# Probabilities turned in halves of 64 queries, and loads, semaphore clears and small products placed anew, in a transformer block with routed experts

## The chip, the core and the metric

The kernel runs on one core of a Trainium2 chip. TensorE multiplies, VectorE, ScalarE and GpSimd work on elements, and SyncE (SP) and the other engines' queues issue DMAs. The metric is the device time of one execution in microseconds. Float32 data throughout, apart from a few small tables in bfloat16.

## The reference

x is (8, 512, 128). One branch is an attention block over x with a window, the other a gated retention. Cut to what matters:

```python
# branch 1, per batch row of T = 512 tokens: 16 query heads, 4 key/value heads of 64
xn   = layernorm(x)
q, k, v = split(rmsnorm(xn) * attn_norm_w @ qkv_w + qkv_b);  q, k = rope(q), rope(k)
s    = q @ k.T / 8, masked to a causal window of 128;  append attn_sink per head
y    = softmax([s, sink])[..., :-1] @ v @ proj_w + proj_b + xn
# routed experts: 32 experts, the 4 best for every token, hidden width 128
g    = rmsnorm(y) * ffn_norm_w @ gate_w + gate_b;  w = softmax(top4(g))
y    = y + sum_k w[k] * (silu(h @ W_up[e_k][:, 128:]) * (h @ W_up[e_k][:, :128])) @ W_down[e_k]
# branch 2: chunked gated retention over the same xn with Wq, Wk, Wv, Wg, Wgt, Wo, its result added
out  = x + retention(xn) + y
```

## The kernel before

The program is a row of blocks, each a set of instruction streams for the engines: `start`, `gates_and_first`, `attention`, `routing`, `experts`, `retention`. Every block has semaphores of its own. `semaphores` (line 81) takes them, and when the block is over clears each on GpSimd's queue (line 87), lets all engines meet at a barrier (line 88) and gives them back.

`start` normalizes x in four turns of eight tiles of 128 tokens, turns it, writes it to DRAM, and loads all weights. SP's queue carries the rows of x, the tables and four clears of the spare blocks of `slots_x` (line 159, 1024 rows of 512 B each, the source a tile of zeros). ScalarE's queue carries 24 weight DMAs (`weight_loads`, line 277) ahead of its first activation, and behind its last copy the two DMAs of W_up (line 287, 2 MB each). GpSimd adds the bias of the projection to each turn (line 178); the turns two and three wait until the buffer has gone out to `x_biased`.

`gates_and_first` works out the decays of the retention (`gt_own`, `tot_own` and their products) and prepares queries, keys and values of row 0: twelve products (`PREP`), ten of them with a rotary embedding. One such piece goes product (line 373), raw copy on ScalarE (389), swap of neighbouring rows by two DMAs on SP's queue (398), sine on GpSimd (403), cosine on VectorE (411), sum (426). A ring of three buffers holds raw and swapped values.

`attention` has 128 steps: a row (8) by a tile of 128 queries (4) by a group of four heads (4). Step `st` turns the probabilities of its four heads (`transposes`), prepares one of the twelve pieces of the next row if `st % 16 < 12` and there is a next row, does the values of the step before (`values`: two pairs of products on column halves, then the reciprocal sums spread by products with the identity, line 671), one of the small products (projection, turned x2, gate, ranks, with a period of four steps) and the scores of the step three ahead (line 599, on row halves of the array, since a head has 64 rows). A matrix of 128 queries by 256 keys is turned as two of 128 by 128; heads 0 and 1 go to PSUM bank 4, heads 2 and 3 to bank 5. ScalarE copies bank 4 to SBUF (line 823), VectorE bank 5 (line 756). The small products write bank 4 too, when it has been copied. In a step that prepares, they stand ahead of the values; in others behind them. The order of each engine's work is written out by hand; TensorE's loop is:

```python
for st in range(END):
    if st < U: transposes(st)
    if prep_step(st) is not None:
        prepare(prep_step(st)); small_products(st)
    if 1 <= st <= U: values(st - 1)
    if prep_step(st) is None: small_products(st)
    if st + 3 < U: scores(st + 3)
```

GpSimd does sine and sum, keeps x2, and sends each token's row to its four slots by indirect DMAs (line 884, 128 rows each).

`routing` counts blocks, loads W_down (line 959, ScalarE's queue, 4096 rows of 512 B), clears 32 tails of `slots_x` (line 907, sixteen DMAs on ScalarE's queue, sixteen on SP's) and loads xT (965). `experts` loads 160 blocks of 128 tokens (1414), turns them (1439), and multiplies (1447, 1456, 1464). `retention` does branch 2, gathers the experts' rows (1381, GpSimd) and stores each row of the output (1390).

## Time and profile before

| | |
|---|---|
| median of 3 runs | 1246.89 us (1243.91 to 1247.6) |
| profiled execution | 1249.41 us, its span 1247.6 us |
| granted TensorE clock, mean | 0.879 |
| TensorE busy | 1012.6 us, 81% of the span |
| VectorE, ScalarE, GpSimd busy | 788.3, 603.6, 490.4 us |
| blocks, us from the span's start | start to 53.2, gates 55.5 to 85.5, attention 87.9 to 706.2, routing 709.6 to 727.2, experts 728.8 to 900.6, retention 902.9 to 1243.2 |
| DMA | 87.20 MB in 101554 packets |

Busy is the time in which an engine had an instruction under way; DMA issues, clears and waits don't count. A time in square brackets behind an instruction is how long its engine sat idle before it, with what ended that. "xN" is a number of instructions; a matrix product in float32 is recorded as two. Queues have a q behind the engine's name (SPq), weight loads of TensorE stand as PEld.

### The profile page before, as it was taken

How to read it: one execution, taken by the hardware profiler on the slowest of the kernel's cores; microseconds unless marked ns; L12 is line 12 of the kernel's file. 1: busy time of each engine (PE TensorE's matmuls, PEld its weight loads, DVE VectorE, ACT ScalarE, POOL GpSimd, SP SyncE). 2: the span in 40 equal slices, each digit the busy share in tenths (PEclk: the TensorE clock that was granted, in tenths of full speed). 3: DMA queues.
4: the chain of work that ended last, by engine and by line, in shares of the span. 5: the costliest groups of instructions: out<-in, count | busy, mean ns of one | idle time of the engine just before them, and what ended most of it. 6: DMA issues, size and time to landing. Idle time of an engine off the chain costs nothing. (4 is left out here: it accounts for less than half of the span.)

```text
span 1247.6 us, 37040 instructions
## 1 busy us (share of the span) xinstructions
PE 1012.6 (81%) x13555; PEld 740.7 (59%) x13570; DVE 788.3 (63%) x2693; ACT 603.6 (48%) x1964; POOL 490.4 (39%) x479
## 2 busy tenths in 40 slices
PE   2759999999999999999998149999786767666752
PEld 2636766767666676667776038888654555444542
DVE  4567778787787877877786317776553346433644
ACT  3437776777677776777775023333252123212300
POOL 1145357374673837647333300000077777400000
PEclk9589999999999999999999569999987677767755
DMA  9831011011111111112000264444312222100000
GB/s 241 252 110 60 27 54 67 31 65 44 65 60 39 65 35 69 58 44 73 23 19 16 87 201 134 133 135 132 90 47 53 55 58 55 44 10 5 11 12 19
DMA packets 101554, 87.20 MB, mean 70 GB/s; under 512 B 14848, under 2 KB 83072, under 8 KB 101376
## 3 DMA queue, kind: packets, MB, share of 16 engines
q1 hardware_dynamic: 76704, 56.72, 14.6%
q0 software_dynamic: 8192, 16.79, 4.7%
q10 hardware_dynamic: 16480, 11.32, 3.3%
q8 instruction: 111, 1.82, 0.6%
q14 instruction: 67, 0.55, 0.2%
HBM read 34.45 MB, written 29.36 MB: 51 GB/s over the span
## 5 line engine op out<-in xcount | busy, mean ns | idle before, releaser
L800 ACT ACTIVATE prob<-prob,negmx 128x257 f32<-128x257 f32 (+1 forms) x512 | 242.5, 477 | 40.0 <-DVE negmx L699 37.6
L699 DVE CUSTOM_DVE_ANT_0 prob<-ps,window,nsink 128x256 f32<-128x256 f32 (+1 forms) x512 | 196.4, 441 | 0.9 <-PE ps L599 0.9
L884 POOL DMA_INDIRECT slots_x<-h,slot x128 | 126.3, 987 | 170.5 <-DVE slot L746 145.6
L403 POOL TENSOR_TENSOR swapped<-swapped,rope_sin 128x512 f32<-128x512 f32 x80 | 103.2, 1291 | 132.6 <-DMA swapped<-raw 132.1
L1381 POOL DMA_INDIRECT weu<-slots_y,slot_y x64 | 66.7, 1042 | 218.7 <-POOLq L88 199.5
L599 PE MATMUL ps<-qk 64*128 64x256 f32 (+1 forms) x1024 | 133.3, 380 | 6.8 <-PEq L88 6.4
L625 PE MATMUL ps<-ident,prob 128*128 128x128 f32 x896 | 126.4, 281 | 10.8 <-DVE carry L738 10.0
L664 PE MATMUL ps<-probT,v 128*64 128x256 f32 x896 | 125.0, 394 | 2.1 <-DVE yT L781 1.9
L625 PEld LDWEIGHTS ps<-ident,prob 128*128 128x128 f32 x896 | 95.9, 141 | 48.7 <-issue 20.5
L599 PEld LDWEIGHTS ps<-qk 64*128 64x128 f32 x1024 | 84.4, 190 | 30.6 <-issue 16.3
L1109 PE MATMUL ps<-vn,At 32*32 32x8 f32 x4096 | 50.1, 199 | 64.6 <-issue 63.7
L373 PE MATMUL ps<-hTs,wqk 128*128 128x512 f32 x160 | 91.0, 658 | 13.7 <-ACT hTs L502 7.9
L781 DVE TENSOR_TENSOR yT<-ps,yT 128x256 f32<-128x256 f32 x128 | 54.2, 423 | 73.6 <-ACT yT L852 71.4
L800 ACT ACTIVATION_READ_ACCUMULATOR prob<-prob,negmx 128x1 f32 x512 | 97.3, 190 | 0.0
L756 DVE COPY probT<-ps 128x512 f32<-128x512 f32 (+1 forms) x128 | 79.3, 620 | 26.1 <-PE ps L625 24.5
L1502 ACT ACTIVATE xTb<-ps,wn 128x256 f32<-128x256 f32 x80 | 37.8, 474 | 118.7 <-PE ps L1439 118.7
L426 POOL TENSOR_TENSOR qk<-qk,swapped 128x512 f32<-128x512 f32 x70 | 89.6, 1279 | 10.5 <-DVE qk L411 0.9
L1447 PE MATMUL ps<-weu,xTb 128*128 x320 | 91.4, 409 | 0.2 <-ACT xTb L1502 0.2
L1109 PEld LDWEIGHTS ps<-vn,At 32*32 32x32 f32 x4096 | 44.7, 127 | 69.4 <-issue 67.9
L1198 ACT ACTIVATE Dm<-ps 128x512 f32<-128x512 f32 x32 | 18.4, 591 | 135.4 <-PE ps L1090 135.4
L389 ACT ACTIVATE raw<-ps,qkb 128x512 f32<-128x512 f32 x80 | 54.9, 686 | 59.8 <-PE ps L373 53.2
L671 PE MATMUL ps<-ident,rden 128*64 128x128 f32 x1024 | 77.8, 273 | 0.0
(216 smaller groups left out, 1955.0 us busy)
## 6 DMA issues: line engine op xcount, KB each, us to landing
swapped<-raw SPq DMA_DIRECT2D x160, 128.0 KB, 2.1
xblk<-slots_x SPq DMA_DIRECT2D x160, 64.0 KB, 2.0
slots_y<-yblk SPq DMA_DIRECT2D x40, 256.0 KB, 2.2
weu<-in_W_up ACTq DMA_DIRECT2D x2, 2048.0 KB, 15.3
acc<-in_x SPq DMA_DIRECT2D x4, 512.0 KB, 10.4
slots_x<-zero SPq DMA_DIRECT2D x4, 512.0 KB, 6.5
xT_kept<-xT SPq DMA_DIRECT2D x4, 512.0 KB, 4.0
x_biased<-xb SPq DMA_DIRECT2D x4, 512.0 KB, 5.5
```

Of the source, the lines that this page charges most:

```text
L373: mm = pe.matmul(m.ps[:, bank, :], m.wqk[:, n, :], m.hTs[:], start=True, stop=True)
L403: nc.gpsimd.tensor_tensor(m.swapped[:, r % RING, :], m.swapped[:, r % RING, :], m.rope_sin[:], ALU.mult).then_inc(s["sin_ready"], 1)
L426: eng.tensor_tensor(out, out, m.swapped[:, r % RING, :], ALU.add).then_inc(s["roped"], 1)
L599: mm = pe.matmul(S[u % 2][:, n, w0:W], m.qk[row:row + DH, r % 2, ch, qt * P:(qt + 1) * P], keys, start=True, stop=True)
L625: mm = pe.transpose(m.ps[:, bank, c:c + P], m.prob[:, u % 4, j, kt * P:(kt + 1) * P], m.ident[:])
L664: pe.matmul(m.ps[DH * half:DH * half + DH, YP, 0:2 * P], m.v[:, r % 2, qt - 1 + kt, (2 * (g // 2) + half) * DH:(2 * (g // 2) + half + 1) * ...
L699: nc.vector.tensor_tensor_reduce(out=m.prob[:, u % 4, j, 1 + w0:1 + W], in0=S[u % 2][:, j, w0:W], in1=m.window[:, w0:W], scale=-(float(DH) ...
L756: nc.vector.tensor_copy(m.probT[:, st % 2, 2:4, w0:2, :], m.ps[:, PT_B, :].rearrange("p (j k i) -> p j k i", j=2, k=2)[:, :, w0:2, :]).the ...
L800: nc.scalar.activation(m.prob[:, u % 4, j, w0:W + 1], m.prob[:, u % 4, j, 1 + w0:W + 2], ACT.Exp, bias=m.negmx[:, u % 2, j:j + 1], scale=-1.0,
L884: pool.indirect_dma_start(a["slots_x"][:, :], slots, m.h2[:, sent, :], None).then_inc(m.rows_sent, 16)
L1109: mm = pe.matmul(m.ps[C * t:C * t + C, c, P + h * DR:P + (h + 1) * DR], m.At[rows, t, h, :], m.vn[rows, b % 2, t * P + h * DR:t * P + (h + ...
L1447: mm = pe.matmul(m.ps[:, 2 + p % 2, 256 * r:256 * r + 256], m.xTb[:, p % 2, r, :], m.weu[:, :, bass.ds(regs[p][r], DFF)], start=True, stop ...
```

## The change

Six edits:

1. The probabilities are turned in two halves of 64 queries: rows 0 to 63 of the array's left operand to bank 4, rows 64 to 127 to bank 5, each with its own part of the identity. Both banks must have been copied before the first transpose, and both are ready with the last. ScalarE copies the first 64 queries of all four heads, VectorE the others.
2. A small product stands ahead of the values in every step.
3. Semaphores of a block are cleared at the head of the next block's GpSimd stream, and the barrier for them goes. The last block's are not cleared.
4. In `start` SP's queue issues the weights and ScalarE's the tables; the four clears of spare blocks move from SP's queue to GpSimd's, one behind each bias.
5. W_up is loaded in eight parts from SP's queue in steps 0 to 7 of attention. W_down is loaded from GpSimd's queue, behind the clears of semaphores. The experts' first load also waits for the sent rows.
6. In `gates_and_first` the products and vector operations of the decays move behind more of the twelve pieces.

```diff
-def semaphores(nc, names):
-    with ExitStack() as ctx:
-        s = {n: ctx.enter_context(nc.semaphore(n)) for n in names.split()}
-        yield s
-        for q in s.values():
-            nc.gpsimd.sem_clear(q)
-        nc.all_engine_barrier()
+def semaphores(nc, m, names):
+    own = ExitStack()
+    s = {n: own.enter_context(nc.semaphore(f"{n}_of_{len(m.names)}")) for n in names.split()}
+    yield s
+    m.before_stack.close()
+    m["before_stack"], m["before_sems"] = own, list(s.values())
+
+def clear_before(nc, m):
+    for q in m.before_sems:
+        nc.gpsimd.sem_clear(q)
...
@@ start, SP
-            for name in TABLES[1:]:
-                sp.dma_start(m[name][:], a[name]).then_inc(m.tables_loaded, 16)
...
-            for b in range(TURNS):
-                sp.dma_start(a["slots_x"][E * REGION + (SPARE + b * rest) * P:E * REGION + (SPARE + (b + 1) * rest) * P, :].rearrange("(r p) n -> p r n", p=P),
-                             bc(m.zero[:, None, :], [P, rest, D])).then_inc(m.slots_cleared, 16)
+            for src, dst in weight_loads(m, a):
+                sp.dma_start(dst, src, allow_slow_non_contiguous=True).then_inc(m.weights_loaded, 16)
@@ start, GpSimd, behind each bias
+                pool.dma_start(a["slots_x"][E * REGION + (SPARE + b * rest) * P:E * REGION + (SPARE + (b + 1) * rest) * P, :].rearrange("(r p) n -> p r n", p=P),
+                               bc(m.zero[:, None, :], [P, rest, D])).then_inc(m.slots_cleared, 16)
@@ start, ScalarE
-            for dst, src in ((dst, src) for src, dst in weight_loads(m, a)):
-                act.dma_start(dst, src, allow_slow_non_contiguous=True).then_inc(m.weights_loaded, 16)
+            for name in TABLES[1:]:
+                act.dma_start(m[name][:], a[name]).then_inc(m.tables_loaded, 16)
...
-            for half in range(2):
-                rows = slice(half * (E // 2), (half + 1) * (E // 2))
-                act.dma_start(m.weu[:, half, :]...).then_inc(m.up_loaded, 16)
@@ gates_and_first, VectorE (TensorE and ScalarE likewise)
-                first(0)
+                for k in range(4):
+                    first(k)
                 dve.wait_ge(s["g_ready"], 1)
                 nc.vector.tensor_tensor(m.gt_own[:], ...)
-                first(1)
-                first(2)
+                for k in range(4, 7):
+                    first(k)
@@ attention, TensorE
                         small_read(u - 1)
+                        if u >= 1:
+                            pe.wait_ge(s["PTs_a"], u)
+                            pe.wait_ge(s["PTs_b"], u)
                         for j in range(HG):
-                            bank, done, read = ((PT_A, "PT_a", "PTs_a"), (PT_B, "PT_b", "PTs_b"))[j // 2]
...
+                            pe.wait_ge(s["exp_done"], HG * u + j + 1)
                             for kt in range(1 if qt == 0 else 0, 2):
-                                c = 256 * (j % 2) + P * kt
-                                mm = pe.transpose(m.ps[:, bank, c:c + P], m.prob[:, u % 4, j, kt * P:(kt + 1) * P], m.ident[:])
-                            if j % 2 == 1:
-                                mm.then_inc(s[done], 1)
+                                for half in range(2):
+                                    rows = slice(DH * half, DH * half + DH)
+                                    c = (2 * j + kt) * DH
+                                    mm = pe.transpose(m.ps[:, PT_A + half, c:c + DH], m.prob[rows, u % 4, j, kt * P:(kt + 1) * P], m.ident[rows, rows])
+                                    if j == HG - 1 and kt == 1:
+                                        mm.then_inc(s[("PT_a", "PT_b")[half]], 1)
...
                             prepare(prep_step(st))
-                            small_products(st)
+                        small_products(st)
                         if 1 <= st <= U:
                             values(st - 1)
-                        if prep_step(st) is None:
-                            small_products(st)
@@ attention, VectorE (ScalarE likewise with PT_A and 0:DH)
-                            nc.vector.tensor_copy(m.probT[:, st % 2, 2:4, w0:2, :],
-                                                  m.ps[:, PT_B, :].rearrange("p (j k i) -> p j k i", j=2, k=2)[:, :, w0:2, :]).then_inc(s["PTs_b"], 1)
+                            nc.vector.tensor_copy(m.probT[:, st % 2, :, w0:2, DH:],
+                                                  m.ps[:, PT_B, :].rearrange("p (j k i) -> p j k i", j=HG, k=2)[:, :, w0:2, :]).then_inc(s["PTs_b"], 1)
@@ attention, SP, behind a step's swap
+                        if st < 8:
+                            half, e0 = st % 2, st // 2 * (E // 4)
+                            sp.dma_start(m.weu[:, half, e0 * DFF:(e0 + E // 4) * DFF]..., a["W_up"][e0:e0 + E // 4, ...]).then_inc(m.up_loaded, 16)
@@ routing
-            act.dma_start(m.wed[:].rearrange("p (e f) -> p e f", f=D), a["W_down"].rearrange("e p f -> p e f")).then_inc(m.down_loaded, 16)
...
+        @block.gpsimd
+        def _(pool):
+            clear_before(nc, m)
+            pool.dma_start(m.wed[:].rearrange("p (e f) -> p e f", f=D), a["W_down"].rearrange("e p f -> p e f")).then_inc(m.down_loaded, 16)
@@ experts, SP
+                sp.wait_ge(m.rows_sent, 16 * NT * TOPK)
```

`clear_before(nc, m)` also stands at the head of GpSimd's stream in `gates_and_first`, `attention`, `retention` and `experts`.

## Rows read from the trace of the kernel before

**Rows 1.** Table of stretches: time, busy time and count by engine, clock, DMA.

```profile
core 0: us, PE busy (x) PEld busy (x) DVE busy (x) ACT busy (x) POOL busy (x), PEclk, DMA share, GB/s
...
87.90:706.20 618.30, 577.56 (x4708) 409.78 (x4708) 464.77 (x1848) 427.37 (x1518) 330.38 (x332) 0.98 0.14 48
706.20:709.60 3.40, 0.00 (x0) 0.00 (x0) 0.00 (x0) 0.00 (x0) 0.00 (x0) 0.50 0.00 0
```

**Rows 2.** Line 87, the semaphore clears: duration, first and last start.

```profile
L87 POOLq EVENT_SEMAPHORE_RANGE_CLEAR  x182: 44/44/48, 53.4 to 1246.9; - x182
```

**Rows 3.** Timeline of the start: start, duration, instruction, idle before it.

```profile
16.86 0.30 ACT L247 ACTIVATE ln<-meanvar,eps_f 128x8 f32<-128x8 f32 x1 [14.83 <-issue]
...
26.15 2.41 POOL L178 TENSOR_TENSOR xb<-xs,projb 128x1024 f32<-128x1024 f32 x1 [25.20 <-DVE xs L201]
...
42.54 2.38 POOL L178 TENSOR_TENSOR xb<-xs,projb 128x1024 f32<-128x1024 f32 x1 [2.76 <-DMA x_biased<-xb]
...
45.06 7.88 ACTq L287 DMA_DIRECT2D weu<-in_W_up  x2
```

**Rows 4.** Timeline of the gates: first raw copy and first sine.

```profile
58.28 0.69 ACT L389 ACTIVATE raw<-ps,qkb 128x512 f32<-128x512 f32 x1 [0.34 <-PE ps L373]
...
64.91 1.27 POOL L403 TENSOR_TENSOR swapped<-swapped,rope_sin 128x512 f32<-128x512 f32 x1 [19.98 <-DMA swapped<-raw]
```

**Rows 5.** The page's costliest groups: busy us, mean ns of one, idle before.

```profile
L884 POOL DMA_INDIRECT slots_x<-h,slot x128 | 126.3, 987 | 170.5 <-DVE slot L746 145.6
...
L625 PEld LDWEIGHTS ps<-ident,prob 128*128 128x128 f32 x896 | 95.9, 141 | 48.7 <-issue 20.5
L599 PEld LDWEIGHTS ps<-qk 64*128 64x128 f32 x1024 | 84.4, 190 | 30.6 <-issue 16.3
```

**Rows 6.** TensorE's groups by line and form: the gates' narrow products.

```profile
L489 PE MATMUL ps<-gt_own,upto 128*32 128x64 f32 x64 | 1.1, 221 | 0.0
```

**Rows 7.** Timeline of one attention step that prepares a piece.

```profile
404.65 1.13 PE L373 MATMUL ps<-hTs,wqk 128*128 128x512 f32 x2 [0.38 <-DVE qk L411]
...
406.83 1.14 PE L599 MATMUL ps<-qk 64*128 64x256 f32 x8
...
407.90 1.09 PE L625 MATMUL ps<-ident,prob 128*128 128x128 f32 x8
...
408.28 0.74 DVE L411 SCALAR_TENSOR_TENSOR qk<-ps,qkb,rope_cos 128x512 f32<-128x512 f32 x1
...
409.07 0.30 PEld L373 LDWEIGHTS ps<-hTs,wqk 128*128 128x128 f32 x2 [0.32 <-DVE qk L411]
```

**Rows 8.** Timeline of a row's last step and of the next row's first.

```profile
385.94 1.09 PE L625 MATMUL ps<-ident,prob 128*128 128x128 f32 x8
...
386.68 0.56 ACT L823 COPY probT<-ps 128x512 f32<-128x512 f32 x1
...
386.96 1.08 PE L664 MATMUL ps<-probT,v 128*64 128x256 f32 x8
...
388.78 0.27 ACT L844 COPY x2Ts<-ps 128x128 f32<-128x128 f32 x1 [1.54 <-PE ps L647]
...
391.17 0.41 PE L650 MATMUL ps<-gatew,x2Ts 128*128 128x32 f32 x2 [0.33 <-ACT probT L823]
```

**Rows 9.** Timeline from attention's end to the experts' first product.

```profile
710.79 9.95 SPq L907 DMA_DIRECT2D slots_x<-zero  x16
...
712.35 12.48 ACTq L907 DMA_DIRECT2D slots_x<-zero  x16
...
734.25 1.11 PE L1439 MATMUL ps<-ident,xblk 128*128 128x128 f32 x4 [18.83 <-DMA xblk<-slots_x]
```

**Rows 10.** Timeline of the end: the last DMA issue.

```profile
1242.62 0.37 SPq L1390 DMA_DIRECT2D out<-acc  x1
```

**Rows 11.** The page's DMA issues: count, KB each, us to landing.

```profile
swapped<-raw SPq DMA_DIRECT2D x160, 128.0 KB, 2.1
...
slots_y<-yblk SPq DMA_DIRECT2D x40, 256.0 KB, 2.2
```

More of the change, by code:

```diff
@@ L138, in start @@
              "biased xn_T h_T xT_ready hT_ready z_done xT_out_0 xT_out_1 biased_out folded")
-    with semaphores(nc, names) as s, nc.Block() as block:
+    with semaphores(nc, m, names) as s, nc.Block() as block:
         @block.sync
@@ L439, in bank @@
         return 4 + k % BANKS
-    with semaphores(nc, names) as s:
+    with semaphores(nc, m, names) as s:
         with nc.Block() as block:
@@ L465, in _ @@
                                         bc(m.tile_of_8[:, None, :, None], [P, TB, P // HR, NC]), ALU.mult).then_inc(s["tot_ready"], 1)
-                for k in range(3, NP + 1):
+                for k in range(7, NP + 1):
                     first(k)
@@ L483, in _ @@
                 mm.then_inc(s["sum_done"], 1)
-                products(3)
+                for k in range(3, 6):
+                    products(k)
                 pe.wait_ge(s["own_ready"], 1)
@@ L490, in _ @@
                 mm.then_inc(s["in_done"], 1)
-                products(4)
+                for k in range(6, 9):
+                    products(k)
                 pe.wait_ge(s["tot_ready"], 1)
                 pe.matmul(m.ps[:, 3, 0:NT * NC], m.head_rows[:], m.tot_own[:].rearrange("p q t c -> p (q t c)"), start=True, stop=True).then_inc(s["tot_done"], 1)
-                for k in range(5, NP):
+                for k in range(9, NP):
                     products(k)
@@ L511, in _ @@
                 act.activation(m.e_out[:], m.ps[:, 0, :], ACT.Exp).then_inc(s["exps"], 1)
-                raw(4)
+                for k in range(4, 7):
+                    raw(k)
                 act.wait_ge(s["in_done"], 1)
                 act.activation(m.e_in[:].rearrange("p b n -> p (b n)"), m.ps[:, 2, :], ACT.Exp).then_inc(s["exps"], 1)
-                raw(5)
+                for k in range(7, 10):
+                    raw(k)
                 act.wait_ge(s["tot_done"], 1)
                 act.activation(m.decay[:], m.ps[:, 3, 0:NT * NC], ACT.Exp).then_inc(s["exps"], 1)
-                for k in range(6, NP):
+                for k in range(10, NP):
                     raw(k)
@@ L898, in routing @@
     names = "n_ready fills_ready nblk_ready cum_ready first_ready delta_ready turned cum_copied ended_ready block_done off_sum tail_ready blk_ready sub_ready exp_ready gsum_ready grec_ready weights_ready"
-    with semaphores(nc, names) as s, nc.Block() as block:
+    with semaphores(nc, m, names) as s, nc.Block() as block:
         def clear_tails(eng, engine, e0):
@@ L984, in retention @@
     ARG_B = (4, 6, 5, 7)
-    with semaphores(nc, names) as s, nc.Block() as block:
+    with semaphores(nc, m, names) as s, nc.Block() as block:
         def turns():
@@ L1376, in _ @@
         def _(pool):
+            clear_before(nc, m)
             for n in range(B):
@@ L1399, in experts @@
     PAIRS = NBLK // 2
-    with semaphores(nc, names) as s:
+    with semaphores(nc, m, names) as s:
         def two(ap, n):
@@ L1494, in _ @@
                     down(p)
+            @block.gpsimd
+            def _(pool):
+                clear_before(nc, m)
             @block.scalar
```

28 lines of the change are left out of this document (14 added, 14 removed).

## The prediction, made before the changed kernel was run

> **What bounds the kernel now.** I read the table of stretches first, with its cuts at the ends of the six blocks. It shows 618.3 us of attention with TensorE busy for 577.56 of them at a granted clock of 0.98, and between the blocks stretches in which no engine is busy [rows 1]. So attention is near TensorE's bound, and every block pays for its end. The line of the semaphore clears comes next: 182 clears of 44 ns, all on GpSimd's queue, from 53.4 us to the last at 1246.9 [rows 2]. Then I read the timelines of the places that the diff touches: the start, where ScalarE's first activation waited 14.83 us and nothing else released it than its own queue of weight DMAs [rows 3]; the gates, where GpSimd's first product of the rotary sine waited 19.98 us for the swapped rows [rows 4]; one middle step and one last step of attention's rows [rows 7, 8]; and the turn into the experts, where TensorE sat 18.83 us until its blocks landed [rows 9]. The chain that ended last runs through TensorE and small waits over the whole span, so a gain counts only where it shortens the last wait of a stage.
>
> **Semaphores cleared by the next block.** The idle stretch behind attention is 3.4 us with 43 clears in it [rows 1]; clears that stand 0.071 us apart give 43 x 0.071 = 3.05, and 0.24 is left for the barrier. All 182 then cost 182 x 0.071 = 12.9 us, and six barriers 6 x 0.24 = 1.4, together 14.3. After the change five groups of clears run on GpSimd at the head of the next block, while the other engines go. What hides them: GpSimd's first work there is the sine at 64.91 [rows 4], its first work in attention comes 9 us in, and the gathers of retention have slack. Without that cover a block would pay at most its own 1.5 to 3.1 us. The sixth group goes altogether; but the end must still wait for the output's DMA, issued at 1242.62 [rows 10], which as the DMAs of half its size lands some 2.2 us later [rows 11], at about 1244.9; the span ended at 1247.6, and with the last steps 2.3 are saved. By place: start 2.1, gates 2.2, attention 3.3, routing 1.5, experts 2.1, end 2.3, together 13.5.
>
> **Start.** The 24 weight DMAs leave ScalarE's queue for SP's, and 16 table DMAs of about 0.5 us each come to ScalarE: its first activation moves from 16.86 [rows 3] to about 11. SP's queue reaches the weights only behind its four loads of rows, at 8.6 instead of 0.8, but issues no tables and clears first: I let them land near 28.5. GpSimd's bias waits for them; it began at 26.15 [rows 3]. Behind each of its four biases of 2.4 us GpSimd now issues one clear of 1024 rows of 512 B, at a price d that the trace does not show for a plain DMA. The nearest row is the indirect DMA of 128 rows, 0.987 us [rows 5]. Low bound: one DMA costs one such issue, d = 0.99. High bound: the price goes by rows, d = 8 x 0.99 = 7.9. GpSimd then ends at 28.5 + 9.6 + 4d, and the biases two and three also wait for the DMA out (the last of them 2.76 us, to 42.54 [rows 3]), which lets the block end no earlier than about 47.5. Before, it ended at 53.2, because ScalarE's W_up issues ran 7.88 us from 45.06 [rows 3]; these are gone from here. So d = 0.99 gives -5.7, d = 3.8 nothing, d = 7.9 +16.5. I take d = 3, a third of the way, since a plain DMA has no addresses to read: 50.6, that is -2.6. Queued behind a slow issue are the next bias, the centring two turns on, and the block's end. The Trainium skill ("DMA: Bandwidth & Descriptors", the section on the anatomy of a DMA from gpsimd) puts such a DMA at about 2 us plus its bytes at 436 GB/s, with nothing for each row; by that the start gives about -5.
>
> **Gates.** The swapped rows were late by W_up's traffic: the sine could begin at 64.91, 19.98 after GpSimd's last work [rows 4], where such DMAs land in 2.1 us [rows 11]. The first raw values are there at 58.97 (58.28 and 0.69 [rows 4]); with two issues of about 0.5 and a landing of 2.1 the sine would begin near 62.2. The loop behind runs at 1.9 us a piece and ends 18 to 20 after. Against the 2.7 stands that the 2.3 us product on VectorE that had filled this wait now lies inside the loop. I take -2.5 (0 to -4.5).
>
> **W_up** comes in eight pieces of 0.5 MB on SP's queue in attention's steps 0 to 7, behind each step's swapped rows; 1.8 us of traffic each at 290 GB/s. It delays the next step's swapped rows by at most that, against a ring of three and two steps (some 8 us) of slack. I cost it at nothing; without that cover it is 8 x 1.8 = 14.
>
> **Attention, the transposes.** Eight transposes of 128 columns took 1.09 us, 0.109 apart [rows 7]. Now they are sixteen of half the array, with 64 moving columns each. If the two halves run together, the phase is 8 x 0.055 = 0.45; if they run one after another or the load of 128 columns limits, it stays at 0.87 or so. For the first speaks that the weight load of a transpose takes 141 ns where the same 128 columns of the score products take 190 [rows 5], so the load is not what spaces them; that the 64 narrow products of the gates took 1.1 us together [rows 6], four at a time; and that eight score products of 256 columns, on the same two row halves, take 1.14 us where two of 512 columns on the whole array take 1.13 [rows 7]: in turn the eight would take twice that. I take 0.45. The Trainium skill ("TensorE: Matmul & The Clock Gate", LDWEIGHTS) says that a load goes by its columns and not by its rows, 128/1.2 = 107 ns; sixteen half loads would then fill at least what eight whole ones did: by it the phase stays at 0.86.
>
> Where 0.43 us a step shows: (a) 84 steps (twelve of each of seven rows) prepare the next row, and their length is a loop: product at 404.65, the raw copy, two exponentials, the copy of y, VectorE's cosine at 408.28, product again at 409.07, which waited 0.32 for that cosine, with the transposes (407.90) beside it [rows 7]. There the saving is off the path. It counts in three of a row's twelve: the first (0.6, see b), the ninth (0.33), the twelfth (0.15), so -1.1. (b) The last four steps of a row prepare nothing and are TensorE's. There the small product now stands before the values, so it must wait for ScalarE's copy of the probabilities. In the step at 385.94 the copy ran 386.68 to 387.24 and the values had begun at 386.96 [rows 8]. Now TensorE ends its turns at 386.5 and waits to 387.2: +0.7 of wait, -0.43 to -0.5 of turning. Over four steps I get +0.43. In return the turned x2 comes early: ScalarE waited 1.54 for it and its backlog held the gate product of the next row's first step by 0.33 [rows 8]; that is the 0.6 in (a). A row gives -1.1 + 0.43 = -0.66, seven rows -4.6, and the last row, all of kind (b), +0.3. Sum -4.3, between -17 (0.15 a step more in the 84, if small stalls fall too) and 0 with fast halves.
>
> **Routing and into the experts.** W_down moves to GpSimd, behind 43 clears (3.1 us, so at the old time plus its price D) and with 4096 rows: D = 0.99 at least, 32 x 0.99 = 31.6 at most; at the share taken for d it is 9.9. ScalarE's tail clears waited till 712.35 and took 12.48, SP's 9.95 from 710.79 [rows 9]. Freed, ScalarE's should take the 9.95 of SP's. The stretch from attention's end to the experts' first product was 734.25 - 706.2 = 28.0 [rows 1, 9]. Now 1.5 to the first tail, 10 for sixteen, 2.1 for the loads of xT, 0.7 to the end, 4.8 to landed blocks and 2 for the last tails: about 21.2. Six MB at 320 GB/s take as long. So -6.8, of which 4.8 are the barriers above, if D stays under 12 (W_down's own 6.2 us behind it) to 18 (if it flows while it is issued). At D = 31.6 the first product comes at 36 to 40, that is +8 to +12. The added wait for the rows sent stands on SP, and those landed before attention's end.
>
> **The sum.** Barriers -13.5, start -2.6, gates -2.5, attention -4.3, routing -2.0: -24.9, against the profiled run of 1249.41 (span 1247.6), which is 2.5 above the median of 1246.89 that I predict from: 1222, and with a little for what I do not see, 1223.
>
> **Rivals.** (1) The halves gain nothing, because each needs a load of 128 columns of its own and loads don't overlap. For it: the phase's spacing of 0.109 [rows 7] may as well be that of such a load; against it the short loads and the narrow products [rows 5, 6]. The rule of the Trainium skill named above gives this case. Then 44 steps of kind (b) (28, and the last row's 16) lose 0.43 and the three of kind (a) their gain, up to +19, and +27 with all of that: I take +20, about 1243. (2) GpSimd's plain DMAs cost by rows: d = 7.9 and D = 31.6. For it: 128 rows cost 0.987 [rows 5] and nothing shows how much of that is fixed. The start gives +16.5 for -2.6, the experts +8 for -6.8: -24.9 + 19.1 + 14.8 = +9, about 1256, slower. It decides from d = 3.8 and D = 12 to 18 on, and takes the whole gain at about 0.85 of the way between the bounds. With (1) too it is 1275. (3) Only the barriers: moved loads and halves bring nothing and cost nothing, -13.5, about 1233. (4) The halves also shorten the 84 steps, because VectorE's copy of its half comes 0.43 earlier: 84 x 0.15 = 12.6 more, about 1210.
>
> **Chances.** Forecast 0.37, (3) 0.15, (4) 0.08, (1) 0.20, (2) 0.20 with (1) in some of it. From no change a measurement can tell about 0.3%, 3.7 us. Of (1) a half is faster, of (2) a tenth, the rest slower or even. Faster 0.70, same 0.12, slower 0.18. The range from 1208 to 1253 leaves out most of (2) and little else. The likeliest case's own range is 1214 to 1234.
>
> **What would show it.** Right: no idle stretch over 0.5 us between blocks; sixteen loads in the phase of turning, pairs a few ns apart, phase under 0.7 us; last steps of a row about as long as before, with an idle of 0.6 before the small product; the bias's clears under 3.5 us apart from their bias; the experts' first product 21 us behind attention. Wrong: turning still 0.9 or longer; GpSimd silent for tens of us before W_down lands; sine products in steps 1 to 8 late, with score products waiting for them.

## The result, and the profile after

| | before | changed | ratio, 95% |
|---|---|---|---|
| median | 1246.89 us | 1237.16 us (1231.6 to 1240.0, 5 runs) | 0.9923 (0.99 to 0.9946) |
| profiled execution, its span | 1247.6 | 1236.4 | |

Forecast was 1223 with a range from 1208 to 1253. The time fell, by 9.7 us and not by 24. Here are the two profiled executions cut at the same work in both:

| from, to | before | changed | difference | forecast |
|---|---|---|---|---|
| start to gates' first copy | 55.50 | 49.31 | -6.2 | -4.7 |
| to attention's first VectorE work | 32.46 | 31.71 | -0.8 | -4.7 |
| to routing's first VectorE work | 621.68 | 619.31 | -2.4 | -7.6 |
| to the experts' first product | 24.61 | 24.84 | +0.2 | -3.5 |
| to retention's first product | 168.7 | 166.1 | -2.6 | -2.1 |
| to the last DMA issue | 339.7 | 342.4 | +2.8 | 0 |
| to the end | 5.0 | 2.7 | -2.3 | -2.3 |
| sum | 1247.6 | 1236.4 | -11.2 | -24.9 |

Four of the seven are off by more than 2 us: gates, attention, the turn into the experts, and retention, which the change does not touch but for its clears. The table of stretches of the changed kernel (time, busy time and count of each engine, granted clock, DMA share, GB/s), to hold against [rows 1]:

```profile
core 0: us, PE busy (x) PEld busy (x) DVE busy (x) ACT busy (x) POOL busy (x), PEclk, DMA share, GB/s
...
81.00:700.10 619.10, 528.63 (x5604) 386.11 (x5604) 460.43 (x1848) 433.48 (x1518) 330.25 (x332) 0.98 0.16 55
```

TensorE was busy 577.56 us in attention and is now 528.63. Those 49 us are 0.38 in each of 128 steps, which is what the halves were to save. The stretch, without its barrier, is as long as before, 619.10 for 618.30. What was freed became idle. The clears, to [rows 2]:

```profile
L92 POOLq EVENT_SEMAPHORE_RANGE_CLEAR  x131: 44/44/48, 49.3 to 893.0; - x131
```

131 are left, the last block's 51 are gone. Timeline of the start, to [rows 3] (start, duration, instruction, idle before it):

```profile
9.05 0.30 ACT L249 ACTIVATE ln<-meanvar,eps_f 128x8 f32<-128x8 f32 x1 [7.02 <-DVE ones_bf L210]
...
23.85 2.33 POOL L176 TENSOR_TENSOR xb<-xs,projb 128x1024 f32<-128x1024 f32 x1 [22.90 <-DMA wo<-in_Wo]
26.13 1.08 POOL L179 DMA_DIRECT2D slots_x<-zero  x1
...
37.17 1.26 POOL L179 DMA_DIRECT2D slots_x<-zero  x1
...
49.31 0.62 ACT L506 COPY hTs<-h 128x512 f32<-128x512 f32 x1 [8.71 <-PEq L143]
```

ScalarE begins at 9.05 instead of 16.86, the weights are there at 23.85, earlier than I had them, and a clear of 1024 rows costs GpSimd 0.89 to 1.26 us. What ends the block is not in this timeline. At a block's end each engine's queue has a DRAIN, and the next block begins when all are over. In the changed kernel GpSimd's and SP's are (duration in ns, start in us):

```profile
L143 POOLq DRAIN  x1: 6826/6826/6826, 42.2 to 42.2; - x1
L143 SPq DRAIN  x1: 7/7/7, 47.2 to 47.2; - x1
```

GpSimd's ends at 49.06, 0.2 us after its last clear, issued at 44.10, has landed (48.84), and 1.9 us after SP's, the next to last. Timeline of the gates, to [rows 4]:

```profile
55.52 1.26 POOL L404 TENSOR_TENSOR swapped<-swapped,rope_sin 128x512 f32<-128x512 f32 x1 [10.53 <-DMA swapped<-raw]
...
62.66 2.28 DVE L461 TENSOR_TENSOR gt_own<-gt,chunk 128x2048 f32<-128x2048 f32 x1
...
71.87 4.22 POOL L404 TENSOR_TENSOR swapped<-swapped,rope_sin 128x512 f32<-128x512 f32 x3 [4.12 <-DMA swapped<-raw]
```

The first sine comes 6.2 us after the stage's first copy instead of 9.4, and then the loop is longer by nearly as much: VectorE's long product stands in it, and GpSimd later waits 4.12 us for rows.

The page's costliest groups (busy us, mean ns of one, idle before), to [rows 5]:

```profile
L634 PEld LDWEIGHTS ps<-ident,prob 64*128 64x128 f32 x1792 | 74.5, 139 | 24.6 <-DVE carry L745 16.9
...
L634 PE MATMUL ps<-ident,prob 64*128 64x64 f32 x1792 | 78.0, 224 | 9.3 <-DVE carry L745 9.1
```

Turning cost 126.4 us of TensorE before and costs 78.0. One step that prepares a piece, to [rows 7]:

```profile
344.42 0.66 PE L634 MATMUL ps<-ident,prob 64*128 64x64 f32 x16
344.58 0.74 DVE L412 SCALAR_TENSOR_TENSOR qk<-ps,qkb,rope_cos 128x512 f32<-128x512 f32 x1
...
345.38 1.12 PE L374 MATMUL ps<-hTs,wqk 128*128 128x512 f32 x2 [0.30 <-DVE qk L412]
```

Sixteen half turns take 0.66 us where eight whole ones took 1.09, and then TensorE waits 0.30 for the cosine of the step before: 0.96 from the first turn to the product, hardly less than before. And the step with the projection near the end of a row (the fourteenth of sixteen), with the step behind it. In the kernel before, ScalarE copies y while the projection runs, and the next copy of probabilities begins 0.69 behind the first turn of its step (382.59), when the first bank is ready:

```profile
379.96 2.05 PE L643 MATMUL ps<-projw,yT 128*128 128x128 f32 x16
...
380.89 0.35 ACT L852 COPY yT<-ps 128x256 f32<-128x256 f32 x1
...
383.28 0.58 ACT L823 COPY probT<-ps 128x512 f32<-128x512 f32 x1 [0.54 <-PE ps L625]
```

The same two steps in the changed kernel:

```profile
368.58 0.66 PE L634 MATMUL ps<-ident,prob 64*128 64x64 f32 x16
369.27 0.59 ACT L830 COPY probT<-ps 128x512 f32<-128x512 f32 x1 [0.18 <-PE ps L634]
...
369.91 2.05 PE L652 MATMUL ps<-projw,yT 128*128 128x128 f32 x16 [0.67 <-ACT probT L830]
371.89 1.08 PE L673 MATMUL ps<-probT,v 128*64 128x256 f32 x8
...
373.45 0.37 ACT L859 COPY yT<-ps 128x256 f32<-128x256 f32 x1 [1.79 <-PE ps L680]
...
373.89 0.67 PE L634 MATMUL ps<-ident,prob 64*128 64x64 f32 x16
...
375.23 0.58 ACT L830 COPY probT<-ps 128x512 f32<-128x512 f32 x1
...
375.86 0.19 PE L647 MATMUL ps<-chosen,before_bf 128*128 128x32 bf16 x1 [1.31 <-ACT probT L830]
```

TensorE waits 0.67 for the copy, the projection takes 2 us ahead of the values, so ScalarE gets y 1.79 us late, does its exponentials late, and copies the next step's probabilities at 375.23, though they had been turned at 374.56. TensorE waits 1.31 for that. The turn into the experts and the end, to [rows 9, 10]:

```profile
701.48 10.71 SPq L919 DMA_DIRECT2D slots_x<-zero  x16
703.02 9.38 ACTq L919 DMA_DIRECT2D slots_x<-zero  x16
703.85 1.74 POOL L981 DMA_DIRECT2D wed<-in_W_down  x1 [5.73 <-issue]
712.43 2.81 ACTq L976 DMA_DIRECT2D xT<-xT_kept  x4
720.26 5.99 SPq L1431 DMA_DIRECT2D xblk<-slots_x  x10
...
725.17 1.11 PE L1457 MATMUL ps<-ident,xblk 128*128 128x128 f32 x4 [18.27 <-DMA xblk<-slots_x]
...
1233.69 0.37 SPq L1407 DMA_DIRECT2D out<-acc  x1
```

ScalarE's tail clears are done 12.1 us behind routing's first work (700.33) for 15.2 before, the queues are free early, and yet SP sends for the blocks 19.9 us behind it, as before (19.8).

How the tails (the last rows of the experts' regions) landed is in the DMA issues of two windows, 700.0 to 705.55 and 705.6 to 712.42 (KB each, median us from issue to landing):

```profile
wed<-in_W_down POOLq DMA_DIRECT2D x1, 2048.0 KB, 12.8
slots_x<-zero SPq DMA_DIRECT2D x8, 64.0 KB, 1.6
slots_x<-zero ACTq DMA_DIRECT2D x5, 64.0 KB, 1.8
```

```profile
slots_x<-zero ACTq DMA_DIRECT2D x11, 64.0 KB, 7.6
slots_x<-zero SPq DMA_DIRECT2D x8, 64.0 KB, 7.4
```

The thirteen tail clears that were issued up to 705.5 landed in 1.6 to 1.8 us. The nineteen behind them took 7.4 to 7.6: they landed from 713.7 on, beside and behind W_down, which landed at 716.66, and the last at 719.73. SP's wait for the tails ends there, and its first block is sent for 0.5 us later.

### The profile page after: what moved, and what is told of

Its sections match the earlier page's. It is cut to its first block and busy times, and to the rows that moved or that the text cites. A ratio compares the mean times of both kernels' runs of the same rounds, so it can differ in the third digit from the quotient of the medians.

```text
span 1236.4 us, 38713 instructions
## 1 busy us (share of the span) xinstructions
PE 965.5 (78%) x14451; PEld 715.5 (58%) x14466; DVE 784.4 (63%) x2693; ACT 609.8 (49%) x1963; POOL 494.6 (40%) x484
## 5 line engine op out<-in xcount | busy, mean ns | idle before, releaser
L634 PEld LDWEIGHTS ps<-ident,prob 64*128 64x128 f32 x1792 | 74.5, 139 | 24.6 <-DVE carry L745 16.9
L763 DVE COPY probT<-ps 128x512 f32<-128x512 f32 (+1 forms) x128 | 79.1, 618 | 12.3 <-PE ps L634 10.0
L634 PE MATMUL ps<-ident,prob 64*128 64x64 f32 x1792 | 78.0, 224 | 9.3 <-DVE carry L745 9.1
```

Of the source, the lines that this page charges most:

```text
L634: mm = pe.transpose(m.ps[:, PT_A + half, c:c + DH], m.prob[rows, u % 4, j, kt * P:(kt + 1) * P], m.ident[rows, rows])
L763: nc.vector.tensor_copy(m.probT[:, st % 2, :, w0:2, DH:], m.ps[:, PT_B, :].rearrange("p (j k i) -> p j k i", j=HG, k=2)[:, :, w0:2, :]).th ...
```

## The experiments

Twelve experiments beside the two kernels, each with its median, the ratio to the kernel before on the same chip, and in the last column the time from attention's first VectorE work to routing's first:

| kernel | median | ratio, 95% | attention |
|---|---|---|---|
| before | 1246.89 | | 621.7 |
| changed | 1237.16 | 0.9923 (0.99 to 0.9946) | 619.3 |
| e1 values first | 1215.56 | 0.9734 (0.9704 to 0.9764) | 599.5 |
| e2 whole turns | 1246.55 | 0.9995 (0.9974 to 1.0015) | 630.8 |
| e5 before, halves only | 1233.93 | 0.988 (0.9853 to 0.9907) | 605.2 |
| e6 before, clears only | 1241.0 | 0.9936 (0.9912 to 0.996) | |
| e9 projection behind | 1226.37 | 0.9812 (0.9779 to 0.9846) | 608.4 |
| e3 decays early | 1233.31 | 0.9887 (0.9842 to 0.9933) | |
| e4 W_down first | 1233.98 | 0.9882 (0.984 to 0.9924) | |
| e11 xT late | 1236.49 | 0.99 (0.9871 to 0.9928) | |
| e7 values and cosine first | 1188.99 | 0.9522 (0.949 to 0.9553) | 568.9 |
| e10 e7 with whole turns | 1213.52 | 0.9719 (0.9692 to 0.9746) | 597.7 |
| e12 before, cosine first | 1227.23 | 0.9825 (0.9795 to 0.9854) | 600.7 |
| e8 all five | 1185.13 | 0.9495 (0.9471 to 0.9518) | |

Stages are compared in one profiled execution of each kernel. In the four kernels whose attention has the same instructions (changed, e3, e4, e11) it took 618.7 to 620.6, so I read nothing into less than 2 us there. Steps are measured from the first turn of one to the first turn of the next.

**e1, values first.** The changed kernel with the old place of the small product:

```diff
                             prepare(prep_step(st))
-                        small_products(st)
+                            small_products(st)
                         if 1 <= st <= U:
                             values(st - 1)
+                        if prep_step(st) is None:
+                            small_products(st)
```

> The changed kernel, with the small product behind the values again in the steps that prepare nothing. Theory A (the halves save TensorE 0.43 us a step, but a preparing step is set by the loop product, raw, exponentials, copy of y, cosine, so the saving shows only in steps that prepare nothing, and there the wait of the small product for ScalarE's copy, 0.67 us, takes it back): the steps at the end of a row fall by 0.4 to 0.9 each, attention by 8 to 14 us, the time to 1224 to 1230. Rival B (the preparing steps lost something too through the new order): attention falls by over 20, to under 1217. Rival C (the order costs nothing; ScalarE or VectorE set these steps as well): no change, 1235 to 1239.

Attention fell by 19.8 us, between A and B; the median fell by 21.6 to 1215.56, which is inside B's range. Each of a row's last four steps fell by 0.6 to 0.7, and the next row's first step grew by 0.75, so a row fell by 1.9 in the mean; the last row, of sixteen such steps, fell by 6.3. Of the other preparing steps only the seventh, ninth and eleventh moved, in some rows and both ways (-0.9 to +0.8), for a reason that no run shows. So it is A's mechanism, with a size that A had too small. The timeline of the step of the projection and the next in this kernel:

```profile
361.22 0.68 PE L634 MATMUL ps<-ident,prob 64*128 64x64 f32 x16
...
361.83 1.08 PE L673 MATMUL ps<-probT,v 128*64 128x256 f32 x8
...
363.28 2.05 PE L652 MATMUL ps<-projw,yT 128*128 128x128 f32 x16
364.24 0.35 ACT L861 COPY yT<-ps 128x256 f32<-128x256 f32 x1
...
365.81 0.67 PE L634 MATMUL ps<-ident,prob 64*128 64x64 f32 x16
...
366.50 0.59 ACT L832 COPY probT<-ps 128x512 f32<-128x512 f32 x1 [0.40 <-PE ps L634]
```

The values begin 0.61 behind the first turn, ScalarE copies y beside the projection, and the next copy of probabilities follows its turn at once. From turn to turn it is 4.59 where the changed kernel has 5.31.

**e9, projection behind.** Which of the small products costs?

```diff
+                        late = prep_step(st) is None and small(st)[1] == 0
+                        if not late:
-                        small_products(st)
+                            small_products(st)
                         if 1 <= st <= U:
                             values(st - 1)
+                        if late:
+                            small_products(st)
```

> The changed kernel, where only the projection (one step in four) goes behind the values again in steps that prepare nothing; the turned x2, the gate and the ranks stay ahead. Theory A2 (the projection's 2 us ahead of the values hold back y, behind it ScalarE's exponentials, and behind these the next step's copy; the short products cost 0.2 us each): some two thirds of what values first gave, -13 us against the changed kernel's 1237, about 1224. Rival (each of the four small products costs alike through its wait for ScalarE's copy, 0.67 us): a third, -7, about 1230.

Attention 10.9 us shorter than the changed kernel, of the 19.8 of e1; the median fell by 10.8. The projection, one step in four, makes 55%; the other three together 45%. It lies between the two expectations, nearer to A2. In a row the fourteenth step, the one of the projection, fell by 0.74 and the one behind it by 0.57; the thirteenth and the sixteenth did not move.

**e2 and e5, the halves by themselves.** e2 takes the changed kernel's `transposes` and its two copies back to whole turns, in substance as below. e5 puts the half turns and their copies, and nothing else, into the kernel before.

```diff
-                                for half in range(2):
-                                    rows = slice(DH * half, DH * half + DH)
-                                    mm = pe.transpose(m.ps[:, PT_A + half, c:c + DH], m.prob[rows, u % 4, j, kt * P:(kt + 1) * P], m.ident[rows, rows])
+                                mm = pe.transpose(m.ps[:, bank, c:c + P], m.prob[:, u % 4, j, kt * P:(kt + 1) * P], m.ident[:])
```

> The changed kernel with the probabilities turned whole again, 128 by 128, all else as changed. Theory A: only the 44 steps that prepare nothing get longer, by 0.43 each, and a few of the others by 0.1: +18 to +26, 1255 to 1263, thus slower than the kernel before. Rival B (the halves gain nothing anywhere, and the small net gain is all from the rest): 1235 to 1240. Rival C (the halves gain in all 128 steps and something else takes it): +45 to +55.

> The kernel before with the half turns alone (small products, clears and loads as before). Theory A: steps that prepare nothing fall by 0.43 each (44 of them, -19), others by about 0.1 (-8): 1218 to 1230. Rival B (TensorE is not what sets those steps either): within 3 us of the kernel before. Rival C (all 128 steps fall by 0.43): -55, about 1192.

Attention's stretches by the table of each:

```profile
79.49:710.25 630.76, 578.45 (x4708) 409.67 (x4708) 466.92 (x1849) 432.23 (x1518) 329.92 (x332) 0.98 0.16 54
```

```profile
87.64:692.87 605.23, 531.32 (x5604) 386.71 (x5604) 460.85 (x1849) 427.21 (x1519) 330.47 (x332) 0.98 0.14 49
```

The first fence is e2, the second e5. Halves are worth 630.8 - 619.3 = 11.5 us behind the new order and 621.7 - 605.2 = 16.5 behind the old, for 46 to 50 us of TensorE (577.6 to 531.3, and 578.5 to 528.6). For e5 A expected 1218 to 1230 and got 1233.93, so it missed too: three of a row's last four steps fell by about 0.5, but the fifteenth did not fall, the others gave 0.4 a row where A had some 1.1, and the last row gave 4.4 where sixteen times 0.43 are 6.9. For e2 A expected +18 to +26 over the changed kernel's median and got +9.4. With whole turns the first bank is ready halfway and ScalarE's copy begins there, so the second half of the turning hides most of the small product's wait for it: 0.24 is left where the changed kernel has 0.67. In that order a row's last four steps differ by about 0.1 or less, and none by 0.43. So halves and new order work against each other: the order costs 12.4 with whole turns (630.8 against 621.7 less 3.3 for its barrier; 11.9 against e6, which has no barrier) and 19.8 with halves.

**e6, clears only.** The kernel before with `semaphores` and `clear_before` of the change, nothing moved.

```diff
-        yield s
-        for q in s.values():
-            nc.gpsimd.sem_clear(q)
-        nc.all_engine_barrier()
+    yield s
+    m.before_stack.close()
+    m["before_stack"], m["before_sems"] = own, list(s.values())
```

> The kernel before with the semaphores cleared by the next block alone, no barrier for them. Theory A: 14.3 us of clears and barriers, of which the end keeps 1.5 for the output's DMA and the turn into the experts gives nothing where the DMA rings set it: -9 to -12, 1235 to 1238. Rival B (the block's own end already waits for DMAs and for GpSimd, so that clears were hidden): -3 or less. If it is -10 and the whole change is -9.6, everything else in the change sums to nothing.

The median fell by 6.7 us, between the two. In its profile the start gives -3.1, gates nothing, attention -2.8, the turn +0.5, the experts -1.7, the end -2.3, together 9.4 of the 14.3 us; retention took 4.0 more, which is within its spread (below). In gates the barrier's 2.2 are swallowed: W_up's traffic, still there, sets the first sine, which comes 1.1 us later behind the first copy than before. At the turn SP sends for the first block 1.4 us earlier than before (18.4 behind routing's first work for 19.8), but xT's 2 MB are then still on their way, and the first product comes 6.7 us behind that issue where it had come 4.8.

**e3, decays early.** The changed kernel with the three streams of `gates_and_first` in their old order.

```diff
-                for k in range(4):
-                    first(k)
+                first(0)
                 dve.wait_ge(s["g_ready"], 1)
                 nc.vector.tensor_tensor(m.gt_own[:], ...)
-                for k in range(4, 7):
-                    first(k)
+                first(1)
+                first(2)
```

> The changed kernel with the products and vector operations of the decays in gates_and_first at their old places. Theory: the 2.3 us product of VectorE stood in the wait for the first swapped rows and now stands inside the loop, where the sine then waits for its rows: the stage from its first copy to attention's first work falls from 31.7 to 27 or 28, the whole by 3 to 4.5. Rival (the loop of nineteen pieces sets the stage in both orders): within 1 us in that stage.

```profile
47.69 0.62 ACT L503 COPY hTs<-h 128x512 f32<-128x512 f32 x1 [7.19 <-PEq L143]
...
51.89 2.28 DVE L460 TENSOR_TENSOR gt_own<-gt,chunk 128x2048 f32<-128x2048 f32 x1
...
76.68 0.39 DVE L712 COPY prob<-nsink 128x4 f32<-128x4 f32 x4 [0.59 <-PEq L442]
```

The long product runs while the first rows are swapped, and the stage takes 76.68 - 47.69 = 29.0 for 31.7. The eight kernels with the new order of this stage had 30.7 to 31.9 from copy to attention, the two with the old order and the changed loads 29.0 and 29.6 (e8). The step is shown, at 2 to 2.7 us; the 27 to 28 that I had expected was a little too good.

**e4 and e11, the turn into the experts.** e4 puts W_down's DMA ahead of the clears, e11 moves the 2 MB of xT from routing into the experts' ScalarE stream, at pairs 8, 12, 16 and 20.

```diff
-            clear_before(nc, m)
             pool.dma_start(m.wed[:]..., a["W_down"]...).then_inc(m.down_loaded, 16)
+            clear_before(nc, m)
```

> The changed kernel with GpSimd's DMA of W_down ahead of the 43 clears of semaphores. Theory: from attention's end to the experts' first product the DMA rings set the time, and they ran at 105 to 250 GB/s in the first 8 us because W_down came behind the clears: with it at the front the stretch falls from 24.8 to about 22, -3 in the whole. Rival (the sixteen tail clears of each queue at 0.6 us set it): no change in the stretch.

> The changed kernel, with the 2 MB of xT loaded during the experts and not in front of them. Theory (the rings set the turn into the experts, 6.3 MB at 320 GB/s): the stretch from routing's first copy to the experts' first product falls from 25.6 by 4 to 6. Rival (the tail clears' issues, 0.6 us each, or the wait for W_down set it): by 1 or less. What the experts lose through the loads beside their own is under 1 us in either case.

The issue of the blocks and the first product, first e4 (routing's first work at 698.41), then e11 (700.54):

```profile
717.04 6.76 SPq L1431 DMA_DIRECT2D xblk<-slots_x  x12
...
722.69 1.12 PE L1457 MATMUL ps<-ident,xblk 128*128 128x128 f32 x4 [18.51 <-DMA xblk<-slots_x]
```

```profile
720.27 5.68 SPq L1428 DMA_DIRECT2D xblk<-slots_x  x10
...
723.75 1.11 PE L1454 MATMUL ps<-ident,xblk 128*128 128x128 f32 x4 [16.64 <-DMA xblk<-slots_x]
```

e4: the blocks are sent for 18.6 us behind routing's first work instead of 19.9, but take 5.7 to land for 4.9, since xT now runs beside them: 24.3 for 24.8, -0.6. e11: they are sent for at 19.7, since the tails don't land sooner, and land in 3.5: -1.6. Both miss the 3 and the 4 to 6 that I had expected. Seven kernels with an unchanged turn had 24.8 to 25.6, so e4's gain is small beside that spread; its median's 3.2 below the changed kernel is not explained by it. With both (e8) the stretch is 22.3, -2.6. The rings (the queues of the DMA engines, which all these transfers share) moved 201 GB/s from 702 to 710 in the changed kernel, and 312 in the same 8 us of the kernel before, where W_down had come first. In both e4 and e11 it is again the last tail whose landing lets SP go on (18.1 and 19.2). With W_down first, the tail clears queue behind it from the third on, and W_down from GpSimd's queue still takes 12.3 us to land for 10.1 from ScalarE's in the kernel before. In the same 8 us of e4 the rings moved 258 GB/s. Why not 312 is left open.

**e7, values and cosine first.** TensorE's wait in the preparing step was on VectorE's cosine, which stands behind the product for y, which waits for ScalarE's copy of y. The cosine needs neither:

```diff
+                        if prep_step(st) is not None:
+                            prepare_cos(nc, m, dve, s, prep_step(st), PREP_BANK, (1 + prep_step(st) // NP) % 2)
                         if 1 <= st <= U:
                             ...
                             nc.vector.tensor_tensor(y, m.ps[:, YP, W:2 * W].rearrange("p (j i) -> p j i", j=2), y, ALU.mult).then_inc(s["yT_ready"], 1)
-                        if prep_step(st) is not None:
-                            prepare_cos(nc, m, dve, s, prep_step(st), PREP_BANK, (1 + prep_step(st) // NP) % 2)
```

> Values first (1215.6), and on VectorE the rotary cosine ahead of the product for y in each step. TensorE's next product of a preparing step waits for that cosine, 23.0 us in 48 steps by the waits of the values-first kernel. Theory B (the loop over the cosine sets those steps): attention -10 to -23, 1193 to 1206. Rival (the steps are set by ScalarE's row of copies and exponentials, or by the values waiting for y, which now comes later): within 3 us of 1215.6, or slower.

1188.99 us, 26.6 below e1 and 58 below the kernel before (61 below its median on the same chip): beyond what the waits by themselves had shown (23.0). The waits of TensorE for VectorE, in e1 and then in e7 (total us, times, longest):

```profile
PE ps L374 <- DVE qk L412: 23.0, 48, 0.8
```

```profile
PE ps L374 <- DVE qk L412: 3.8, 12, 0.6
```

Attention is 568.9 us with TensorE busy 526.7 of them. Only preparing steps moved, by 0.1 to 0.8 in the mean of the rows and the first of a row not at all; the last row, which prepares nothing, took 85.6 and 85.5 from its first turn to routing.

**e10 and e12, what is a half turn worth, and what is the cosine's place.** e10 is e7 with whole turns, e12 the kernel before with e7's edit of VectorE alone.

> Values first and cosine first (1189.0), with whole turns. Theory B (the cosine's wait hid the halves' saving in preparing steps; once it is gone the halves save TensorE 0.43 in most steps): +25 to +45, 1214 to 1234. Rival (the halves stay worth what they are without it, 16 us of attention): about 1205.

> The kernel before with VectorE's cosine ahead of the product for y, nothing else. Theory B: with whole turns TensorE reaches the preparing product 0.93 us after the step's start, where the cosine held it to 0.97 to 1.04, so there is little to gain: -3 to -10 us. Rival (the cosine's place is worth the same 26 us with whole turns): about 1221.

```profile
79.39:677.07 597.68, 568.33 (x4708) 408.38 (x4708) 460.50 (x1849) 429.01 (x1518) 329.69 (x332) 0.98 0.17 57
```

```profile
87.06:687.80 600.74, 567.49 (x4708) 408.20 (x4708) 460.28 (x1849) 429.19 (x1519) 329.99 (x332) 0.98 0.14 50
```

The first fence is e10, the second e12. With the cosine out of the way the halves are worth 597.7 - 568.9 = 28.8 us of attention, 24.5 in the median: theory B, just below its range. The cosine's place is worth 20.9 us with whole turns and 30.6 with halves (e1 to e7). For e12 I had expected 3 to 10, and the rival, which said 26, was nearer. The wait for the cosine in a step was 0.3 to 0.4 us before too [rows 7], and I had taken that for all there was. That its delay also carries from step to step, through the raw copy and ScalarE, would explain the rest, but no run shows it by itself.

**e8, all five.** Values first, cosine first, decays early, W_down ahead of the clears, xT late.

> The changed kernel with values first, cosine first, decays early, W_down ahead of the clears and xT late. If the stages add up: 1189.0 less 2.7 (gates), 0.6 (W_down) and 4 to 6 (xT): 1180 to 1182. If the rings are still the bound of the turn, or the gates' gain was only that run's: 1186 to 1189.

1185.13 us, the fastest here, 0.9495 of the kernel before; 3.9 below e7, where 7 to 9 would have been the sum and 0 to 3 the other expectation. Gates took 29.6 (2.2 less than e7), attention 569.3, the turn 22.3 (2.5 less), and retention 349, 4.5 more than in e7 at the same granted clock of 0.71.

## Why the prediction was wrong

The table's sum was forecast at -24.9 and came out at -11.2. Of the difference attention holds 5.2, the gates 3.9, the turn into the experts 3.7 and retention 2.8; start and experts gave 2 more than forecast.

**Semaphores.** Mechanism and price stand: clears run beside the next block's work. The step that failed is "By place: ... gates 2.2, ... routing 1.5". Both were counted where another thing ends last (e6): W_up's traffic in the one, xT's in the other. In e3, where W_up was gone too, the gates are 3.5 us shorter than before; in the changed kernel that was spent in the loop. Gates and experts were also a little too dear: 22 clears and a barrier are 1.8 by the forecast's own price, not 2.2 and 2.1.

**Start.** Right in kind, mis-sized by 1.5 us in this execution: d was 0.89 to 1.26 us and not 3. The gates' first copy came at 47.7 to 49.3 in the ten kernels with the changed start and at 55.5 to 56.1 in the three with the old one, so the whole is some 7.5 rather than 6.2. (With d = 3 the forecast's terms add up to 50.1, not 50.6.) What it left out is that GpSimd's end also waits for its last clear to land, 49.06 for the 44.99 at which the issue was over; without that the block could have ended with SP's at 47.2, and no run moves that clear. The rows of this case give the price of a DMA on GpSimd: 128 indirect rows 0.98, 1024 plain rows 1.04 in the mean, 4096 plain rows 1.74, so most of it is fixed, and rival (2) is out. The rule of the Trainium skill ("DMA: Bandwidth & Descriptors", anatomy of a DMA from gpsimd), a fixed part and no price by rows, has the kind right. An estimate by its figures, 2 us and 0.5 MB at 436 GB/s, is 3.2 us to landing; these clears took 4.7 to 6.7, with other traffic beside them.

**Gates.** The first sine came about as predicted (6.2 us behind the stage's first copy for 6.7). "I take -2.5" failed: the long product cost what the traffic had given (e3). Setting -2.7 for the sine against 2.3 for the product gives next to nothing, which is what came; I had named both and not subtracted them.

**Attention.** Of the forecast's terms: half turns do run side by side, 0.66 us for 1.09, and rival (1) is out. The Trainium skill's rule ("TensorE: Matmul & The Clock Gate", LDWEIGHTS) gives the time of one load by its columns, an estimate of 107 ns for 128 by its formula, and I had let rival (1) read it as the spacing of loads. The trace has 139 ns for one, and yet sixteen loads pass in that 0.66, one every 0.041, so loads overlap here. That preparing steps are set by a loop over the cosine is shown by e7, e10 and e12. What failed is the size in kind (b): "Over four steps I get +0.43 ... the last row, all of kind (b), +0.3". Measured from the kernel before to the changed one, a row's last four steps grew by 0.21, 0.21, 0.69 and 0.22, together 1.33, and the last row by about 2.0 without its barrier; the first step gave 0.75 for the 0.6 forecast, and the other preparing steps 0.8 in all for 0.5. I priced the wait for the copy (0.67, right), which alone would be the 0.2 of three of the steps, and not what the projection ahead of the values does to y, to ScalarE's exponentials and to the next copy, 1.31 us one step later. The halves were too large as well: my terms held 22.3 for them (18.9 in the 44 steps, 3.4 in the ninth and twelfth of the others) and 18.0 against them for the order, while e5 shows 16.5 and e1 19.8. The net forecast was -4.3; the table's -2.4 is +0.9 once the barrier's 3.3 are taken out. The effects by single edits do not add up to that within 2.4, and the seventh, ninth and eleventh steps, which vary by up to 1 us from kernel to kernel, hold that rest. None of this touches attention's last 15 us, in which TensorE has nothing to do (from 691.11 before and 685.50 in the changed kernel) while GpSimd sends rows.

**The turn into the experts.** "About 21.2" from attention's end came out at 25.1 (725.17 less 700.1). I freed ScalarE's queue and moved W_down behind the clears, and had written that six MB at 320 GB/s take as long, but let them start at once. They started at 200 GB/s, and the step that failed is the 2 us "for the last tails": the last one was issued at 712.04 and took 7.7 us to land, since the clears before it stood behind W_down. And xT, costed as an issue of 2.1, was hidden in that wait.

**Retention.** Not in the forecast. Its code is the same in all kernels apart from the clears; from first product to the end it took 340.9 to 346.3 in ten of the kernels with the new end, and 349.1 in e8, with mean granted clocks of 0.70 to 0.73. The +2.8 of the table is within that spread, so it is no effect of the change that I could show.

By its number the result is nearest to forecast (3), "Only the barriers" at 1233, but not by its reason: -9.7 is, roughly, -16 for halves, -9 for clears, -4 for the start, and +20 for the order of the small products. That it came near (3) is chance. W_up among attention's steps cost nothing that shows: the first eight steps, which carry it, took 35.0 us in e1, and 35.2 in e5, where it was loaded in the start.

## What to carry to other kernels

An engine that is busy 93% of a stretch may still not be what sets it: find the loop that crosses engines, and look at the last wait in it. Here a short wait for a cosine in each step and an order of small products hid 17 of the 29 us that a faster phase on TensorE is worth, and moving one vector instruction up was worth more than the whole change. Before a product is put ahead of another, follow the result of the one that is pushed back through every engine up to the next step; the wait at the place itself, 0.67 us, was half of what the next step then waited. Whoever lets GpSimd issue a block's last DMA should look at when it lands, since the block may end with it. A cheaper operation can also take away the cover of a wait behind it, so two edits that are tested together should each be tested without the other.

## What the runs showed of the hardware

- Sixteen transposes of 64 rows by 128 columns with 64 moving columns, in turns on the two row halves of the array and into two banks, take 0.66 us, eight of 128 by 128 take 1.09; a weight load is 139 ns long in the one and 141 in the other.
- GpSimd is held 0.89 to 1.26 us by a plain DMA of 1024 rows of 512 B and 1.74 us by one of 4096.
- GpSimd's DRAIN at the end of the start and of routing lasts until the DMA that it issued last has landed: to 49.06 with the clear landed at 48.84, and to 716.75 with W_down landed at 716.66. ScalarE's ended at 715.44 with its last part of xT landing at 724.37, SP's at 712.37 with a tail landing at 718.80.
- DMAs of 64 KB on SP's and ScalarE's queues landed in 1.6 to 1.8 us, and in 7.4 to 7.6 once 2 MB issued by GpSimd were under way.
- Retention at a mean granted clock of 0.70 to 0.73 takes 341 to 349 us from run to run, with the same instructions.
